# Windowed attention after a group normalization: keys of the first two tiles on VectorE, fillers on TensorE, and a reordered end

**Profile.** The page is one execution under the profiler, slowest core; times in us unless marked ns, Lnnn a source line. Parts: engine busy times, 40 slices in busy tenths (PEclk is TensorE's granted clock), DMA queues, the critical chain, the costliest instruction groups (busy, mean ns, idle before and its releaser), DMA issues.

```text
span 589.7 us, 20914 instructions; the slowest of 8 cores (585.9 to 589.7 us)
## 1 busy us (share of the span) xinstructions
PE 408.7 (69%) x8999; PEld 341.8 (58%) x7783; DVE 468.6 (79%) x799; ACT 285.4 (48%) x578; POOL 340.0 (58%) x618
## 2 busy tenths in 40 slices
PE   0000000000058999999999999999999999999994
PEld 0000000000046778788888888888888888888873
DVE  2689987898944788788888887888888888888774
ACT  1000000000016767677767777677677776776751
POOL 7000000000057787788888888888888888788820
PEclk9999999999999999999999999999999999999997
DMA  8999999999903897979989999988899899988664
GB/s 239 310 348 343 341 333 336 341 341 333 345 34 82 173 220 195 226 192 227 233 208 228 241 245 217 242 229 207 221 245 226 222 224 230 236 211 245 163 171 148
DMA packets 81861, 140.80 MB, mean 239 GB/s; under 512 B 9570, under 2 KB 58980, under 8 KB 75620
## 3 DMA queue, kind: packets, MB, share of 16 engines
q1 hardware_dynamic: 80640, 138.45, 85.9%
q10 hardware_dynamic: 1124, 1.01, 0.7%
HBM read 76.50 MB, written 25.17 MB: 172 GB/s over the span
## 4 chain that ended last, share of the span: by engine, by line
PE 65%; DVE 2%; ACT 2%; POOL 1%; issue 1%; POOLq 0%; ACTq 0%
PE ps L632 55%; PE ps L641 6%; PE ps L752 5%; DVE folded_v L505 1%; DVE x_buf L534 1%; ACT folded_v L598 1%; ACT folded_k L590 1%; POOL pooled_b L307 0%; DVE pl L528 0%; POOL pooled_a L307 0%; POOL z_b L307 0%; POOL k_b L342 0%; ACT scores L604 0%; POOL kl_a L338 0%; ACT kv L583 0%
## 5 line engine op out<-in xcount | busy, mean ns | idle before, releaser
L590 ACT ACTIVATE folded_k<-ps 128x1024 f32<-128x1024 f32 (+1 forms) x128 | 96.8, 808 | 97.2 <-PE ps L632 97.2
L479 DVE BATCH_NORM_STATS2 stats<-stat_x 128x6 f32<-128x512 f32 x192 | 117.0, 676 | 31.0 <-DMA stat_x<-stat_source 30.9
L505 DVE TENSOR_TENSOR folded_v<-ps,folded_v 128x768 f16<-128x768 f32 (+1 forms) x128 | 91.0, 753 | 27.0 <-ACT folded_v L598 27.0
L576 ACT ACTIVATE kh_a<-pooled_a 128x128 f16<-128x128 f32 x64 | 19.9, 310 | 184.3 <-POOL pooled_b L307 184.0
L632 PEld LDWEIGHTS ps<-ph,vw 96*128 96x128 f16 (+1 forms) x2048 | 78.5, 106 | 27.7 <-issue 25.6
L632 PE MATMUL ps<-ph,vw 96*128 96x64 f16 (+1 forms) x2048 | 92.9, 197 | 1.6 <-DVE pl L528 1.6
L351 POOL TENSOR_TENSOR rstd<-spread,power 128x2 f32<-128x2 f32 x1 | 0.7, 720 | 152.1 <-DVE spread L493 152.1
L641 PE MATMUL ps<-pl,vw 96*128 96x64 f16 (+1 forms) x1024 | 83.3, 194 | 0.0
L632 PE MATMUL ps<-part,same_group 128*128 128x1 f32 x2 | 0.6, 364 | 118.7 <-DVE part L442 118.7
L632 PE MATMUL ps<-kv,wq 32*128 32x128 f32 x1536 | 76.8, 290 | 3.8 <-issue 1.9
L598 ACT ACTIVATE folded_v<-ps 128x768 f16<-128x768 f32 (+1 forms) x128 | 76.3, 648 | 1.6 <-PE ps L632 0.9
(11 more groups left out here) (99 smaller groups left out, 974.2 us busy)
## 6 DMA issues: line engine op xcount, KB each, us to landing
stat_x<-stat_source SPq DMA_DIRECT2D x48, 1024.0 KB, 22.0
vw<-folded_v SPq DMA_DIRECT2D x384, 96.0 KB, 3.9
x_buf<-x SPq DMA_DIRECT2D x64, 384.0 KB, 5.4
y<-x_buf SPq DMA_DIRECT2D x64, 384.0 KB, 4.2
wkv<-Wkv ACTq DMA_DIRECT2D x1, 384.0 KB, 12.4
wq<-Wqt ACTq DMA_DIRECT2D x1, 256.0 KB, 16.9
wo<-Wo ACTq DMA_DIRECT2D x1, 192.0 KB, 7.8
out_bias<-out_bias_hl ACTq DMA_DIRECT2D x8, 0.4 KB, 6.4
```

The costliest lines, as they stand in the source:

```text
L479: last = nc.vector.bn_stats(stats[span][:, at:at + 6], stat_x[k][:, BN * b:BN * b + BN])
L505: nc.vector.tensor_tensor(t[:, heads, 1], view, t[:, heads, 0], ALU.subtract).then_inc(v_fv, 1)
L590: last = nc.scalar.activation(to, given, ACT.Copy)
```

**Timings so far.**

| what | us |
| --- | --- |
| median of 3 runs | 594.27 (592.07 to 594.43) |
| the profiled execution, its own time | 591.44 |
| its span, slowest core | 589.7 (cores: 585.9 to 589.7) |
| PE, matmuls | 408.7 busy (69%) |
| PEld, weight loads | 341.8 (58%) |
| DVE | 468.6 (79%) |
| ACT | 285.4 (48%) |
| POOL | 340.0 (58%) |
| chain that ended last | 65% PE, 2% DVE, 2% ACT, 1% POOL |

**Reference program.**

```python
def layer(x, Wq, bq, Wk, bk, Wv, bv, Wo, bo, rel_table):      # x: (4, 256, 256, 192) float32
    return x + attention(group_norm(x, 32), ...)

def group_norm(v, G, eps=1e-5):     # over the image and the 6 channels of a group
    g = v.reshape(B, H, W, G, C // G)
    return (g - g.mean((1, 2, 4))) / sqrt(g.var((1, 2, 4)) + eps)

def attention(x, ...):
    x = roll(x, (-4, -4), axis=(1, 2))
    xw = windows of 8 x 8 tokens                              # 64 queries each
    xd = xw max-pooled 2 x 2                                  # 16 keys each
    q, k, v = xw @ Wq + bq, xd @ Wk + bk, xd @ Wv + bv        # 6 heads of 32
    attn = q k^T / sqrt(32) + bias(rel_table), with the shift mask
    out = softmax(attn) v @ Wo + bo
    return roll(windows back to the image, (4, 4))
```

**Modification.**

- VectorE computes the normalized keys of tiles 0 and 1, and their low parts; GpSimd makes the tokens of tile 0 meanwhile, and keys from tile 2 on. The two halves of the pooling of tile 1 are moved between the steps of the statistics' last stage.
- The 9 fillers on TensorE (384 columns each) are replaced: 40 behind chunk 60 of the 64, 14 behind chunk 62, 4 behind chunk 63, then the matmul of the mean, 2 more, the matmuls of the variances, and 10 more.
- In the last steps VectorE takes the low probabilities and the maxima ahead of the addition. The output of tile 62 uses other PSUM columns (`P_X + PX`), so that `attend(62)` and `attend(63)` no longer wait for the addition of the tile right before. The output of tile 63 is added and stored in two pieces: the 512 columns that `attend(63, 0)` wrote, then the other 256.

```diff
 STEPS = ROWS * BLOCKS
+
+EARLY = 2
 TOK, KEYS = WB * NQ, WB * NK
 WH = WB // 2
 
@@ -52,7 +54,9 @@
 
 FIRST_POOL = 44
 
-WARM = 9
+
+WARM = ((CHUNKS - 4, 40), (CHUNKS - 2, 14), (CHUNKS - 1, 4))
+WARM_MEAN, WARM_KEYS = 2, 10
 ZS = 4
 AHEAD = 6
 SLOTS = 10
...
+        def output_at(n):
+
+            return P_X + PX if n == STEPS - 2 else P_O
 
 
...
@@ -228,6 +237,12 @@
                                  folded_v[n % 2][:, VALUE_SLOTS.index(h)]).then_inc(s_vw[k], 16)
 
             def store(n):
+                if n == STEPS - 1:
+                    sp.wait_ge(v_last, 1)
+                    sp.dma_start(out[n, :, TB:TX], x_buf[n % SLOTS][:, TB:TX]).then_inc(s_o[n % SLOTS], 16)
+                    sp.wait_ge(v_y, n + 1)
+                    sp.dma_start(out[n, :, 0:TB], x_buf[n % SLOTS][:, 0:TB]).then_inc(s_o[n % SLOTS], 16)
+                    return
                 sp.wait_ge(v_y, n + 1)
                 sp.dma_start(out[n], x_buf[n % SLOTS][:]).then_inc(s_o[n % SLOTS], 16)
 
...
@@ -352,17 +369,13 @@
             pool.wait_ge(g_rstd, 1)
             pool.wait_ge(v_shift, 1)
 
-            keys_a(0)
-            keys_b(0, 0)
-            pool.wait_ge(g_keys, 2)
-            keys_b(0, 1)
-            pool.wait_ge(g_keys, 3)
-            low_keys_a(0)
-            pool.wait_ge(g_low, 1)
-            low_keys_b(0)
-            pool.wait_ge(g_low, 2)
-            for j in range(-3, STEPS):
-                new, low, ready = inside(j + 4), inside(j + 3) and j > -3, inside(j + 2)
+            tokens_a(0)
+            tokens_b(0, 0)
+            pool.wait_ge(g_z, 2)
+            tokens_b(0, 1)
+            pool.wait_ge(g_z, 3)
+            for j in range(EARLY - 4, STEPS):
+                new, low, ready = inside(j + 4), inside(j + 3) and j + 3 >= EARLY, inside(j + 2) and j + 2 > 0
                 if low:
                     low_keys_a(j + 3)
                 if new:
...
@@ -450,18 +463,47 @@
                 dve.wait_ge(v_span, 3 * span + 2)
                 nc.vector.tensor_scalar(to[:, 2:3], to[:, 2:3], count, None, ALU.mult).then_inc(v_span, 1)
 
-            def pool_keys(n):
+            def pool_rows(n):
 
                 dve.wait_ge(s_x[n % SLOTS], 16 * (n // SLOTS + 1))
                 if n:
                     dve.wait_ge(v_pool, n)
                 view = x_buf[n % SLOTS][:].rearrange("p (w m n) -> p w m n", m=4, n=NK)
                 nc.vector.tensor_tensor(pool_half[:], view[:, :, 0:2], view[:, :, 2:4], ALU.max).then_inc(v_half, 1)
+
+            def pool_columns(n):
                 dve.wait_ge(v_half, n + 1)
-                if n >= 2:
-                    dve.wait_ge(g_keys, 3 * n - 3)
+                if 2 <= n < 2 + EARLY:
+                    dve.wait_ge(v_keys, 3 * (n - 2) + 3)
+                elif n >= 2:
+                    dve.wait_ge(g_keys, 3 * (n - 2 - EARLY) + 3)
                 nc.vector.tensor_tensor(pooled[n % 2][:].rearrange("p n w -> p w n"), pool_half[:, :, 0],
                                         pool_half[:, :, 1], ALU.max).then_inc(v_pool, 1)
+
+            def pool_keys(n):
+                pool_rows(n)
+                pool_columns(n)
+
+            def early_keys(n):
+
+                def affine(to, given, rows, column):
+                    return nc.vector.tensor_scalar(to, given, rstd[rows, column:column + 1],
+                                                   shift[rows, column:column + 1], ALU.mult, ALU.add)
+
+                dve.wait_ge(v_pool, n + 1)
+                affine(pooled_a[n][:], pooled[n][:, :, WH:], slice(0, 128), 0).then_inc(v_keys, 1)
+                for half in range(2):
+                    own, cols = slice(CB * half, CB * half + CB), slice(WH * half, WH * half + WH)
+                    affine(pooled_b[n][0:CB, :, cols], pooled[n][own, :, 0:WH], own, 1).then_inc(v_keys, 1)
+
+                    dve.wait_ge(v_keys, 3 * n + 2 + half)
+
+            def early_low_keys(n):
+                dve.wait_ge(a_keys, n + 1)
+                nc.vector.tensor_tensor(kl_a[n][:], pooled_a[n][:], kh_a[n][:], ALU.subtract).then_inc(v_low, 1)
+                dve.wait_ge(v_low, 2 * n + 1)
+                nc.vector.tensor_tensor(k_b[n][CB:128], pooled_b[n][0:CB], k_b[n][0:CB], ALU.subtract).then_inc(v_low, 1)
+                dve.wait_ge(v_low, 2 * n + 2)
 
             span = 0
...
@@ -488,13 +530,20 @@
             dve.wait_ge(v_chain, 2)
             nc.vector.scalar_tensor_tensor(moments[:, 1:2], deviation[:], deviation[:], part[:, 1:2],
                                            ALU.mult, ALU.add).then_inc(v_moments, 1)
+            pool_rows(1)
             dve.wait_ge(p_var, 1)
             of_channels = acc(P_N + 2, 4).rearrange("p (k m) -> p k m", m=2)
             nc.vector.tensor_tensor(spread[:], of_channels[:, :, 1], eps[:], ALU.add).then_inc(v_var, 1)
             nc.vector.tensor_scalar(minus_mean[:], of_channels[:, :, 0], -1.0, None, ALU.mult).then_inc(v_chain, 1)
+            pool_columns(1)
             dve.wait_ge(v_chain, 3)
             dve.wait_ge(g_rstd, 1)
             nc.vector.tensor_tensor(shift[:], minus_mean[:], rstd[:], ALU.mult).then_inc(v_shift, 1)
+            dve.wait_ge(v_shift, 1)
+            for n in range(EARLY):
+                early_keys(n)
+            for n in range(EARLY):
+                early_low_keys(n)
 
             of_scores = acc(P_S, WH * HK).rearrange("p (a n) -> p a n", n=NK)
 
...
+            def finish_tile(n):
                 dve.wait_ge(p_av, n + 1)
-                nc.vector.scalar_tensor_tensor(x_buf[k][:], acc(P_O, TX), 1.0 / UP, x_buf[k][:],
-                                               ALU.mult, ALU.add).then_inc(v_y, 1)
-
-            for j in range(-4, STEPS + 3):
-                if inside(j - 3):
-                    add_input(j - 3)
-                if inside(j):
-                    maxima(j)
-                if inside(j - 2):
-                    low_probs(j - 2)
-                if inside(j + 4) and j > -4:
+                add_input(n, slice(0, TX)).then_inc(v_y, 1)
+
+            def finish_last():
+
+                dve.wait_ge(p_last, 1)
+                add_input(STEPS - 1, slice(TB, TX)).then_inc(v_last, 1)
+                dve.wait_ge(p_av, STEPS)
+                add_input(STEPS - 1, slice(0, TB)).then_inc(v_y, 1)
+
+            for j in range(EARLY - 4, STEPS + 3):
+                if j >= STEPS - 1:
+                    if inside(j - 2):
+                        low_probs(j - 2)
+                    if inside(j):
+                        maxima(j)
+                    if j - 3 < STEPS - 1:
+                        finish_tile(j - 3)
+                    else:
+                        finish_last()
+                else:
+                    if inside(j - 3):
+                        finish_tile(j - 3)
+                    if inside(j):
+                        maxima(j)
+                    if inside(j - 2):
+                        low_probs(j - 2)
+                if inside(j + 4):
                     pool_keys(j + 4)
                 if inside(j):
                     totals(j)
...
                 k = n % 2
-                act.wait_ge(g_keys, 3 * n + 3)
+                if n < EARLY:
+                    act.wait_ge(v_keys, 3 * n + 3)
+                else:
+                    act.wait_ge(g_keys, 3 * (n - EARLY) + 3)
                 if n >= 2:
                     act.wait_ge(p_kv, n - 1)
...
                 k = n % 2
-                pe.wait_ge(g_low, 2 * n + 2)
+                if n < EARLY:
+                    pe.wait_ge(v_low, 2 * n + 2)
+                else:
+                    pe.wait_ge(g_low, 2 * (n - EARLY) + 2)
                 if n:
                     pe.wait_ge(a_kv, n)
...
@@ -759,15 +835,20 @@
                 if part == 0:
                     pe.wait_ge(v_p, n + 1)
                     pe.wait_ge(s_vw[n % 3], 16 * HEADS * (n // 3 + 1))
-                    if n:
+                    if n == STEPS - 2:
+                        pe.wait_ge(v_fv, 2 * STEPS)
+                    elif n == STEPS - 1:
+                        pe.wait_ge(v_y, n - 1)
+                    elif n:
                         pe.wait_ge(v_y, n)
+                at_output = output_at(n)
                 for w in (range(WB) if part == 0 else (0, 4, 1, 5, 2, 6, 3, 7)):
                     half, g = w // WH, w % WH
                     if part == 0:
-                        o = acc(P_O + TB + NQ * w, NQ)
+                        o = acc(at_output + TB + NQ * w, NQ)
                         first = w == 0
                     else:
-                        o = acc(P_O + NQ * g, NQ, slice(CB * half, CB * half + CB))
+                        o = acc(at_output + NQ * g, NQ, slice(CB * half, CB * half + CB))
                         first = g == 0
                     cols = slice(0, CA) if part == 0 else slice(CA, C)
                     for step, (s, t) in enumerate(((0, ph[k]), (0, pl[k]), (1, ph[k]))):
@@ -776,18 +857,27 @@
```

(58 more changed lines are left out.)

**Effect.** Change in run time: -1.4%.

The kernel takes 584.96 us (median; 583.7 to 586.52) against 593.17 us before, measured beside it: the ratio is 0.9863, with a 95% interval of 0.9826 to 0.9899, so 8.1 us less (1 - 0.9863 times 593.17). The profiled execution took 583.7 us, and its slowest core, number 7, spans 582.0 us (cores: 579.4 to 582.0).

A forecast was written before the change was run, and what follows sets the result against it. Transfers and VectorE's statistics bound the kernel until the normalization constants are known, TensorE from the first scores on. Start 3.3 us plus end 4 us, 7.3 us of 594.27, gives 587.0 us, range 583.5 to 591.0.

The forecast's parts named there:

- The end: Last tiles: low probabilities first, another bank for the second last output and two pieces end the chain near 585.7 instead of 589.7, 4 us.
- The delay by the fillers queued ahead of the mean's matmul: Before the mean: 58 fillers from 154.3, clock rising after 4 to 6 us, end near 166, 2 us behind 164.03.
- the rival in which it does not rise: Clock stays low under the fillers: mean at 172.9, 8.9 us late, keys' matmuls slow, 596 us; no separate chance given.
- The first keys 2 us earlier behind the shift: Start: VectorE makes both tiles' keys in three short operations each instead of GpSimd's two microseconds, so keys come 2 us earlier.
- The matmuls at twice the rate up to the first scores: Start, first keys to first scores: TensorE, at 1.2 GHz before, was to run its matmuls at twice the rate.
- ScalarE's copies: Start: with keys earlier and matmuls faster, these order the chain, and scores start near 175.9, 5.3 us earlier.
- The start as a sum: Statistics to first scores: scores 5.3 us earlier, against 2 us of filler delay, net 3.3 us saved.
- the keys of the second tile ready right behind the first: Start: with VectorE making both tiles' keys, tile 1's were to be ready right behind tile 0's; no separate size given.
- The middle stays: Tiles between the start and the last ones: TensorE bounds them at about 6.2 us a tile, and no saving was expected.

**Why the prediction held in its sum, and where its steps missed.**

Forecast were 587.0 us with a saving of 7.3 us; measured are 584.96 us and 8.1 us. The main cause of the gain is the end of the kernel, with the start second: from VectorE's last maxima (its reduction of the last tile's scores) to the end of a core it takes 11.24 us instead of 14.79, mean of the eight cores, and the new end alone on the old kernel gave a ratio of 0.9936 (0.991 to 0.9961), 3.8 us. The start gives 2.0 us (first maxima at 180.37 instead of 182.39); the new start with the old end gave a ratio of 0.9961 (0.9928 to 0.9994), part of it in the middle. The remaining 1.7 us of the mean span came from the middle, which was forecast to stay.

- **The end, 4 us forecast, 3.6 us measured: right in the chain and nearly in size.** The chain was low probabilities behind an addition, attention at half rate, one whole addition, one whole store. In the new end the low probabilities go first. The attention of the last tile starts at 577.09, and the first addition, which needs half of it, follows 0.9 us later; before it was 583.55 and 2.3 us. Part of that is the clock. The last stretches of the kernel after (core 7), windows in us, with length, busy times of PE, PEld, DVE, ACT and POOL, granted clock, DMA share and GB/s,

```profile
574.00:576.00 2.00, 1.75 (x52) 1.63 (x36) 1.18 (x2) 0.59 (x1) 0.19 (x1) 1.00 0.59 79
576.00:578.00 2.00, 0.99 (x37) 0.89 (x22) 1.12 (x3) 0.00 (x0) 0.00 (x0) 1.00 0.86 320
578.00:580.00 2.00, 0.44 (x24) 0.33 (x14) 1.01 (x2) 0.00 (x0) 0.00 (x0) 0.86 1.01 339
```

  against the same of the kernel before (core 4):

```profile
582.00:584.00 2.00, 0.45 (x9) 0.45 (x7) 1.49 (x2) 0.00 (x0) 0.00 (x0) 0.50 0.15 57
584.00:586.00 2.00, 1.80 (x43) 1.57 (x27) 0.15 (x1) 0.00 (x0) 0.00 (x0) 0.50 0.38 151
```

  The granted clock now stays at 1.00 until the last matmuls, in seven of the eight cores, where it was 0.50 in all eight: with the waits shorter, TensorE keeps its rate up to the last tile, and the last attention takes 1.35 us instead of 2.25 us. The store gives nothing: from the end of the last addition to the end of the core it is 3.00 us, mean of the cores, and was 2.95. Of the 3.6 us, 0.9 hang on something that the forecast did not see: with the new end alone on the old kernel the stretch took 12.1 us, since there a packet of TensorE's instructions is under way in seven of the eight cores when the last store is issued, and in the whole change it has landed at least 3.5 us before. The order of VectorE's work, the other PSUM columns and the addition in two pieces were always changed together, so their shares are not shown.

- **The delay by the fillers queued ahead of the mean's matmul, 2 us forecast, 1.6 us measured: right.** The clock rises 5.1 us behind the first filler in core 7 and 3.2 to 5.7 us behind it in the eight cores, where 4 to 6 us were assumed, and the rival in which it does not rise did not happen. The Trainium skill, page "TensorE: Matmul & The Clock Gate", section "Part 1: The HAM clock gate (the "warmup" mystery)", has TensorE at 1.2 GHz when cold and at 2.4 GHz after sustained work, and cold again after an idle stretch. By that rule the trace agrees, in both directions: the fillers' weight loads come each 0.32 us and then each 0.16 us, and behind the idle 2.55 us the matmuls of the first keys double their spacing again, from 0.06 to 0.11 us (in four of the eight cores they have the double spacing from the first).

- **The first keys 2 us earlier behind the shift, since VectorE makes them: missed in size, 0.9 us.** The first matmul with keys follows the shift by 3.10 us instead of 3.97. VectorE's operations are short, but it makes the keys of tile 1 before it returns to the low keys of tile 0. Timeline of the kernel after:

```profile
169.67 0.35 DVE L490 TENSOR_SCALAR pooled_a<-pooled,rstd,shift 128x128 f32<-128x128 f32 x1
169.93 0.82 DVE L490 TENSOR_SCALAR pooled_b<-pooled,rstd,shift 64x64 f32<-64x64 f32 x2
170.79 0.31 ACT L649 ACTIVATE kh_a<-pooled_a 128x128 f16<-128x128 f32 x1 [163.56 <-DVE pooled_b L490]
170.79 0.54 DVE L490 TENSOR_SCALAR pooled_a<-pooled,rstd,shift 128x128 f32<-128x128 f32 x1
171.01 0.29 ACT L650 ACTIVATE k_b<-pooled_b 64x128 f16<-64x128 f32 x1
171.24 0.79 DVE L490 TENSOR_SCALAR pooled_b<-pooled,rstd,shift 64x64 f32<-64x64 f32 x2
172.06 0.29 DVE L503 TENSOR_TENSOR kl_a<-pooled_a,kh_a 128x128 f16<-128x128 f32 x1
```

  ScalarE has the high keys of tile 0 at 171.30; the low ones start at 172.06, behind 1.2 us of tile 1. This gap is 0.76 us in all eight cores and was 0.15 us before, so it accounts for 0.6 of the 1.1 us that are missing; no run had VectorE take the low keys first.

- **The matmuls at twice the rate up to the first scores: wrong.** This is the step that failed. The fillers behind the variances end 2.55 us before the keys come, and the first keys' matmuls begin at half rate in four cores and lose the full rate soon after in the others (within 0.5 us in core 7): the first part of the folding takes 1.44 us, as before the change, in all cores but one. With 16 fillers more in that gap it took 0.82 us in all eight, so the idle stretch costs the rate. It does not do so without exception: with the fillers put half the statistics earlier and the gap left, one core of eight folded in 0.82 us. ScalarE's copies were forecast to order the start once the matmuls are fast, and with the gap filled one did, but not by its own length: TensorE waited 1.74 us for the copy of the folded keys, which stood in ScalarE's program behind the high keys of tile 2 and so behind GpSimd. The Trainium skill, page "PSUM — Partial Sum Buffer", section "Engine vs sequencer instructions", calls ScalarE's queue a strict FIFO; the trace agrees, with ScalarE idle for 2.06 us, the last 0.8 us of them with its next work ready. With the two exchanged the way from first keys to first maxima went from 8.5 to 7.35 us, and 0.9 us of it came back as a wait for GpSimd in tile 1.

- **The start as a sum, 3.3 us forecast, 2.0 us measured.** The step from the first keys to the first maxima did shorten by 2.6 us, and 2.0 us of that by a part of the forecast that came true, the keys of the second tile ready right behind the first: TensorE waited 1.6 to 1.8 us for them before and nothing after, and from the first keys' matmuls to the second's it is 4.28 us instead of 6.26, mean of the cores. The fillers have next to no part in it. Without those ahead of the mean the whole step took 9.36 us against 9.26, and the shift came 1.5 us sooner, so the first maxima were at 179.0 instead of 180.4.

- **The middle stays: wrong by 1.7 us.** Idle time of TensorE for which the profile names no releaser fell between the third and the last maxima from 2.1 us a core to 0.5 us (means of eight; single cores had 1.3 to 3.1 us before and 0 to 1.4 us after), which is the size of the difference. In the other kernels these gaps were 0.7 to 1.6 us in the mean and up to 3.1 us in a core. The traces tie them to TensorE's instructions, which arrive in packets of 16 KB: of the 102 gaps over 0.3 us in the eight kernels, 100 end 1.3 to 1.8 us after such a packet has landed (the other two 1.29 and 1.80 us after), while the packets come 5.9 us apart. So TensorE most likely stood still for want of instructions. The change does nothing to the work in the middle, but its fillers shift all later instructions of TensorE against these packets. The three kernels without them have 15 to 23 such gaps and a middle of 378.7 to 379.7 us, the five with them 6 to 13 gaps and 377.0 to 377.8 us. Since each was profiled once, that the shift sets the number of gaps is likely but not shown, nor is why one packet comes late and the next does not.

So the sum came out within 0.8 us of the measured saving by luck, because misses stand against each other: 1.3 us too much at the start and 0.4 us too much at the end, 1.7 us too little in the middle.

**What to carry to other kernels.**

Where the last tiles of a pipeline form a chain, count what each step waits for only because of the loop's order or a shared buffer, and remove that for the last tiles alone; here it gave 3.8 us. Fillers that keep the clock up must last until the real work arrives and must not stand in a queue ahead of something urgent: here they did neither, cost 1.5 us and bought 0.1 us. Before a faster matmul is counted as a gain at a start, follow the queues of the engines behind it in their program order; removing one wait at the start only uncovered the next. And an edit that changes the length of an engine's program also moves where its instruction packets fall; here 0.9 us at the end went with that, and perhaps more in the middle.

**What the hardware showed that was not expected.**

- The last store of 128 KB was issued in 0.33 to 0.47 us and landed after 1.9 to 2.7 us in all cores of the four kernels with some 60 fillers more and the new end, and was issued in 0.33 to 1.39 us and landed after 2.6 to 3.9 us in the cores of the two without. With as many fillers placed half the statistics earlier the end was the short one again (11.04 us against 12.30 us without). What goes with it is TensorE's last packet of instructions (16 KB on DMA queue q8). In 14 of the 16 cores of the slow kind it is under way while SyncE issues the store, and the issue ends 0.15 to 0.41 us after it has landed; in the two others and in the 32 cores of the fast kind it has landed before the issue begins, which then takes no more than 0.47 us.
- Over 380 us of steady work TensorE lost 0.5 to 2.1 us a core, mean of the cores, in gaps that no semaphore explains. Of the 102 over 0.3 us, 100 end 1.3 to 1.8 us after such a packet landed, so these are most likely waits for its own instructions.
- One kernel differs from core to core by up to 5 us in the middle (375.5 to 380.4 us with the early fillers), about half of it in these gaps of TensorE (0 and 2.7 us in those two cores). Differences of one or two microseconds in the time of the slowest core are not a verdict on a change; the stretches between fixed events, averaged over the cores, tell more.
